# Turning a low-rank factor in f32r, and sums of operands made by accumulating transfers, in a Strassen-Winograd product on eight cores

## What was changed

G is split into its rounded part and its rest before it is turned, both as f32r, so that the turn is an f32r matmul with an f32r identity; after it one copy is left. The buffer for G is doubled. T1 is B11 as loaded, with B12 added by a transfer of GpSimd's queue that accumulates into SBUF; T4 is T2 with B21 added in the same way; S1 is A21 loaded again over A11, with A22 accumulated. B12 is loaded a second time for T1. The signs of the seeds follow. The order of P2, its banks and the order of the first late strip change too.

```diff
-P2_ORDER = [4, 5, 7, 6, 0, 1, 3, 2]
+P2_ORDER = [4, 7, 5, 6, 0, 1, 3, 2]
+P2_BANKS = [4, 7, 5, 6, 2, 4, 7, 5]
...
-        gt, _ = sb("gt", [P, GROUPS, RANK])
-        ident, _ = sb("ident", [P, P])
+        gt, _ = sb("gt", [P, 2, GROUPS, RANK], F32R)
+        ident_r, _ = sb("ident", [P, P], F32R)
...
-        LATE_ORDER = [[T2, T3, T4, T1, B22]] + [[T2, T1, B22, T3, T4]] * (STRIPS - 1)
+        LATE_ORDER = [[T2, T3, T1, T4, B22]] + [[T2, T1, B22, T3, T4]] * (STRIPS - 1)
...
+            sp.wait_ge(s_summed, sums_until(S3, 1))
+            sp.dma_start(a11, x_t[:, 0:KQ, H:TOK]).then_inc(s1_begun, 16)
...
-                for i in range(4):
+                for i in range(3):
                     load_quad(s, i)
...
+            def round_g(i):
+                act.wait_ge(product_done, STRIPS + i + 1)
...
+                nc.scalar.copy(gt_hi(i), three(p2_bank(i)[:, H:HX])).then_inc(gt_rounded, 1)
...
+            def copy_g(n):
                 t = g_tile(n)
                 act.wait_ge(g_turned, n + 1)
+                nc.scalar.copy(up[0:HALF, t * P:(t + 1) * P], turned[0:HALF, G_COLS]).then_inc(g_ready, 1)
...
+            def rest_g(i):
+                dve.wait_ge(gt_rounded, i + 1)
+                rest(gt_lo(i), p2_bank(i)[:, H:HX], gt[:, i % 2, 1], gt_ready)
...
             def sum_g(s):
...
+                nc.vector.tensor_tensor(gt_hi(n), three(b), three(p5), ALU.add).then_inc(odd_rounded, 1)
+                dve.wait_ge(odd_rounded, s + 1)
+                nc.vector.tensor_tensor(g_part[:], b, gt[:, n % 2, 1].bitcast(F32), ALU.subtract).then_inc(odd_parted, 1)
+                dve.wait_ge(odd_parted, s + 1)
+                nc.vector.tensor_tensor(gt_lo(n), g_part[:], p5, ALU.add).then_inc(gt_ready, 1)
...
-                to, p, r = ((b11, b12, b11), (t2, b22, b11), (b12, b12, b22), (b21, b21, t2))[i]
-                nc.vector.tensor_tensor(to, p, r, ALU.subtract).then_inc(t_summed, 1)
+                to, p, r, op = ((t2, b22, t1, ALU.subtract), (b12, b12, b22, ALU.subtract))[i - 1]
+                nc.vector.tensor_tensor(to, p, r, op).then_inc(t_summed, 1)
...
             for s in range(STRIPS):
+                q = quads[s % 2]
+                pool.wait_ge(quad_landed[s % 2][0], 16 * (s // 2 + 1))
+                if 2 * s < KQ:
+                    for tile in range(2):
+                        at_ = q[:, 0, (2 * s + tile) % KQ]
+                        nc.gpsimd.tensor_tensor(at_, at_, ident, ALU.add).then_inc(t1_diagonal_added, 1)
+                    pool.wait_ge(t1_diagonal_added, 2 * (s + 1))
+                pool.dma_start(q[:, 0], w_t[quad_chunk(s, 1)], accum_op=ALU.add).then_inc(t1_summed, 16)
+                i = 1 if 2 * s < KQ else 2
+                at_ = q[:, i, (2 * s + 1) % KQ]
+                pool.wait_ge(quad_landed[s % 2][i], 16 * (s // 2 + 1))
+                nc.gpsimd.tensor_tensor(at_, at_, ident, ALU.add).then_inc(quad_diagonal_added, 1)
+                if s == 0:
+                    pool.wait_ge(s1_begun, 16)
+                    pool.dma_start(a11, x_t[:, KQ:KC, H:TOK], accum_op=ALU.add).then_inc(s1_summed, 16)
+                t4 = late_raw(s, T4)
+                pool.wait_ge(t_ready, late_nth(s, T2) + 1)
+                if 2 * s >= KQ:
+                    at_ = t4[:, 2 * s % KQ]
+                    nc.gpsimd.tensor_tensor(at_, at_, ident, ALU.add).then_inc(t4_diagonal_added, 1)
+                    pool.wait_ge(t4_diagonal_added, s - KQ // 2 + 1)
+                pool.dma_start(t4, w_t[quad_chunk(s, 3)], accum_op=ALU.add).then_inc(t4_summed, 16)
...
             def turn_g(n):
-                pe.wait_ge(gt_ready, n + 1)
+                pe.wait_ge(gt_ready, n + 2)
...
-                nc.tensor.matmul(turned[0:HALF, G_COLS], gt[:].rearrange("p g r -> p (g r)"), ident[:],
-                                 start=True, stop=True).then_inc(g_turned, 1)
+                nc.tensor.matmul(turned[0:HALF, G_COLS], gt_all(n), ident_r[:], start=True, stop=True
+                                 ).then_inc(g_turned, 1)
```

More of the change, by code:

```diff
@@ L124, in two_adapter_layers @@
         ops_a12 = at("ops_a12", xa12_at, [P, 2, 2, KQ, P], F32R)
+        g_part = at("g_part", xa12_at + 4 * 2 * 2 * KQ * P, [P, RANK])
         quads1 = at("quads1", x_raw_at, [P, 4, KQ, P])
         ops_x = at("ops_x", x_raw_at + 4 * KQ * TOK, [P, 2, 2, KQ, P], F32R)
+        ident = ident_r[:].bitcast(F32)
         scale = up_raw[:, DIM:DIM + 1]
@@ L159, in two_adapter_layers @@
         x22_landed = [sem(f"x22_landed{u}") for u in range(UNITS)]
+        s1_begun = sem("s1_begun")
+        s1_summed = sem("s1_summed")
         first_landed = sem("first_landed")
         raw_landed = [sem(f"raw_landed{i}") for i in range(RAW)]
-        quad_landed = [[sem(f"quad_landed{g}_{i}") for i in range(4)] for g in range(2)]
+        quad_landed = [[sem(f"quad_landed{g}_{i}") for i in range(3)] for g in range(2)]
         first_diagonal_added = sem("first_diagonal_added")
@@ L168, in two_adapter_layers @@
         quad_diagonal_added = sem("quad_diagonal_added")
+        t4_diagonal_added = sem("t4_diagonal_added")
+        t4_summed = sem("t4_summed")
+        t1_diagonal_added = sem("t1_diagonal_added")
+        t1_summed = sem("t1_summed")
         a11_rounded = sem("a11_rounded")
@@ L201, in two_adapter_layers @@
         p1_seeded = sem("p1_seeded")
+        gt_rounded = sem("gt_rounded")
         gt_ready = sem("gt_ready")
+        odd_rounded = sem("odd_rounded")
+        odd_parted = sem("odd_parted")
         g_turned = sem("g_turned")
-        g_rounded = sem("g_rounded")
         g_ready = sem("g_ready")
@@ L250, in early_bank, with p2_bank, c11_until @@
         def early_bank(j):
-            return banks[4 + EARLY[j][1] % FIRST]
+            which, s = EARLY[j]
+            return banks[4 + s % FIRST] if which == 1 else p2_bank(P2_ORDER.index(s))
+        def p2_bank(i):
+            return banks[P2_BANKS[i]]
+        def c11_until(bank):
+            return max(i for i in range(STRIPS) if P2_BANKS[i] == bank) + 1
         def raw_wait(engine, j):
@@ L258, in two_adapter_layers @@
         S_OPERANDS = [(xs3, a21), (xs2, a22), (xs1, a11), (xs4, a12)]
-        SUM_ORDER = [(i, half) for i in range(4) for half in range(2)]
+        SUM_ORDER = [(i, half) for i in (S3, S2, S4) for half in range(2)]
         def sums_until(i, half):
@@ L281, in late_raw, with quad_diagonals @@
             q = quads[s % 2]
-            return (t2_raw(s), q[:, 0], q[:, 2], q[:, 1], q[:, 3])[i]
-        def t2_raw(s):
-            return w_raw[:, s % 2] if s else x_raw[:, 0:KQ, H:H + P]
+            return (q[:, 3], q[:, 0], q[:, 2], q[:, 1], q[:, 3])[i]
+        def quad_diagonals(s):
+            return s + 1
         def late_nth(s, i):
@@ L303, in two_adapter_layers, with gt_hi, gt_lo, gt_all @@
         G_COLS = slice(3 * P, 4 * P)
+        def gt_hi(n):
+            return gt[:, n % 2, 1:GROUPS]
+        def gt_lo(n):
+            return gt[:, n % 2, 0]
+        def gt_all(n):
+            return gt[:, n % 2].rearrange("p g r -> p (g r)")
+        def three(cols):
+            return cols.unsqueeze(1).to_broadcast([P, GROUPS - 1, RANK])
         block = ctx.enter_context(nc.Block())
@@ L325, in load_quads @@
                     sp.wait_ge(s_ready, 2 * (S1 + 1))
-                    sp.wait_ge(t_ready, 1)
-                    sp.wait_ge(t_summed, 4)
                 else:
                     sp.wait_ge(t_ready, LATE * (s - 1))
-                for i in range(4):
+                for i in range(3):
                     load_quad(s, i)
             def load_quads_2():
-                for i, n in ((1, T3), (3, T4), (0, T1), (2, B22)):
+                for i, n in ((1, T3), (0, T1), (2, B22)):
                     sp.wait_ge(t_ready, late_nth(0, n) + 1)
@@ L485, in round_z1, with round_c @@
                                ).then_inc(z1_rounded[half], 1)
+            def round_c():
+                act.wait_ge(z_done[0], 1)
+                nc.scalar.copy(gt_hi(0), three(z_banks[0][:, H:HX])).then_inc(c_rounded, 1)
             def copy_c():
[L489 to L493, removed]
                 act.wait_ge(c_turned, 1)
-                nc.scalar.copy(cross[:, HALF:P], turned[0:HALF, 0:HALF]).then_inc(c_rounded, 1)
+                nc.scalar.copy(cross[:, HALF:P], turned[0:HALF, 0:HALF]).then_inc(c_ready, 1)
             def save_p1(s):
@@ L527, in seed_p1 @@
                 s = P2_ORDER[i]
-                act.wait_ge(c11_staged, i - FIRST + 1)
-                nc.scalar.copy(banks[4 + s][:, 0:HX], u2[:, s]).then_inc(p1_seeded, 1)
+                if i > FIRST:
+                    act.wait_ge(c11_staged, i - FIRST)
+                nc.scalar.copy(p2_bank(i)[:, 0:HX], u2[:, s]).then_inc(p1_seeded, 1)
             def round_s(i, half):
@@ L533, in round_s @@
                 k = slice(half * KQ // 2, (half + 1) * KQ // 2)
-                act.wait_ge(s_summed, sums_until(i, half))
+                if i == S1:
```

(204 more changed lines are left out.)

39 lines of the change are left out of this document (13 added, 26 removed).

## The program it belongs to

```python
# x: (8, 512, 2048); one adapter of each layer per batch, rank 16
Bx  = einsum('bni,bri->bnr', x, B0[id0])
x   = x + einsum('bnr,bor->bno', Bx, A0[id0])            # layer 0, scaling 1.0
low = einsum('bsi,bri->bsr', x, a1[id1])
x   = x + einsum('bsi,oi->bso', x, weight) + bias \
        + scale[id1] * einsum('bsr,bor->bso', low, b1[id1])   # layer 1
```

## The kernel as it stood

| what | value |
|---|---|
| time, median of 3 runs | 209.35 us (209.19 to 209.49) |
| the profiled execution's own time | 208.39 us |
| its span, slowest core | 206.6 us (cores 203.8 to 206.6) |
| TensorE busy | 199.5 us (97%), 1503 matmuls |
| VectorE busy | 150.2 us (73%) |
| ScalarE busy | 104.5 us (51%) |
| GpSimd busy | 22.8 us (11%) |
| DMA | 34.73 MB, 168 GB/s in the mean |
| TensorE share of the chain that ended last | 46%, VectorE 2%, ScalarE 1% |

### One profiled run, no edit

The page is one execution under the profiler, slowest core; times in us unless marked ns, Lnnn a source line. Parts: engine busy times, 40 slices in busy tenths (PEclk is TensorE's granted clock), DMA queues, the critical chain, the costliest instruction groups (busy, mean ns, idle before and its releaser), DMA issues.

```text
span 206.6 us, 3756 instructions; the slowest of 8 cores (203.8 to 206.6 us)
## 1 busy us (share of the span) xinstructions
PE 199.5 (97%) x1503; PEld 190.4 (92%) x1503; DVE 150.2 (73%) x176; ACT 104.5 (51%) x175; POOL 22.8 (11%) x30
## 2 busy tenths in 40 slices
PE   7959999999999999999999999999999999999994
PEld 5749999999989899999998999999999999999994
DVE  1446677879999979879797996687686686684201
ACT  2356495496739757574275453633633633633010
POOL 4020000314200000304011002020030030000000
PEclk9996999999999999999999999999999999999999
DMA  3999999939970007993085492870960860100102
GB/s 56 286 308 233 257 325 318 299 135 247 292 305 26 29 25 162 267 371 117 6 263 216 91 319 77 218 269 0 228 257 0 262 225 25 51 3 25 49 5 76
DMA packets 16465, 34.73 MB, mean 168 GB/s; under 512 B 1952, under 2 KB 10144, under 8 KB 16384
## 3 DMA queue, kind: packets, MB, share of 16 engines
q1 hardware_dynamic: 16240, 33.58, 52.9%
q0 software_dynamic: 208, 0.92, 1.7%
HBM read 30.29 MB, written 4.19 MB: 167 GB/s over the span
## 4 chain that ended last, share of the span: by engine, by line
PE 46%; DVE 2%; ACT 1%; issue 1%; DVEq 0%
PE bank L1042 15%; PE bank L1044 14%; PE bank L1046 14%; PE bank L1094 1%; PE bank L1057 1%; DVE w_ops L737 1%; DVE quads L861 1%; DVE w_raw L861 1%; ACT w_ops L566 1%; ACT stage L603 0%; ACT bank L575 0%; ACT ops_a L566 0%; DVEq L811 0%
## 5 line engine op out<-in xcount | busy, mean ns | idle before, releaser
L1042 PE MATMUL bank<-xa,w_ops 128*128 128x272 f32 (+1 forms) x152 | 44.6, 293 | 0.2 <-ACT bank L591 0.2
L1044 PE MATMUL bank<-xa,w_ops 128*128 128x272 f32 (+1 forms) x152 | 43.7, 288 | 0.0
L1046 PE MATMUL bank<-xa,w_ops 128*128 128x272 f32 (+1 forms) x152 | 43.7, 287 | 0.0
L1042 PE MATMUL bank<-xs,w_ops 128*128 128x272 f32 (+1 forms) x112 | 32.5, 290 | 0.4 <-ACT bank L575 0.4
L1046 PE MATMUL bank<-xs,w_ops 128*128 128x272 f32 (+1 forms) x112 | 32.0, 286 | 0.0
L1044 PE MATMUL bank<-xs,w_ops 128*128 128x272 f32 (+1 forms) x112 | 32.0, 286 | 0.0
L1042 PEld LDWEIGHTS bank<-xa,w_ops 128*128 128x128 f32 x152 | 28.8, 190 | 1.4 <-issue 0.9
L1044 PEld LDWEIGHTS bank<-xa,w_ops 128*128 128x128 f32 x152 | 29.0, 191 | 0.0
L1046 PEld LDWEIGHTS bank<-xa,w_ops 128*128 128x128 f32 x152 | 28.8, 189 | 0.0
L1036 POOL TENSOR_TENSOR quads<-quads,ident 128x128 f32<-128x128 f32 x16 | 14.7, 926 | 106.7 <-DMA quads<-w_t 106.7
L1042 PEld LDWEIGHTS bank<-xs,w_ops 128*128 128x128 f32 x112 | 21.2, 189 | 1.3 <-issue 0.7
(11 more groups left out here) (130 smaller groups left out, 449.8 us busy)
## 6 DMA issues: line engine op xcount, KB each, us to landing
quads<-w_t SPq DMA_DIRECT2D x32, 512.0 KB, 8.2
w_raw<-w_t SPq DMA_DIRECT2D x12, 512.0 KB, 10.0
x_raw<-x_t SPq DMA_DIRECT2D x16, 256.0 KB, 10.4
out_t<-stage SPq DMA_DIRECT2D x32, 128.0 KB, 6.5
raw_s<-w_t SPq DMA_DIRECT2D x3, 512.0 KB, 8.6
first_raw<-w_t SPq DMA_DIRECT2D x1, 512.0 KB, 5.6
ids<-ids_in SPq DMA_DIRECT2D x1, 4.5 KB, 1.7
ids_up<-ids_in SPq DMA_DIRECT2D x1, 2.2 KB, 6.7
```

What stands on the lines that cost most here:

```text
L1042: nc.tensor.matmul(bank_[:, at_], op[:, 0, k], x_op[:, k, 0, at_], start=fresh and k == 0, stop=False, skip_group_check=not fresh)
L1044: nc.tensor.matmul(bank_[:, at_], op[:, 0, k], x_op[:, k, 1, at_], start=False, stop=False, skip_group_check=not fresh)
L1046: return nc.tensor.matmul(bank_[:, at_], op[:, 1, k], x_op[:, k, 0, at_], start=False, stop=stop and k == KQ - 1, skip_group_check=not fresh)
```

## Timing with the edit

Slower: a run takes 1.8% more time than it did.

The changed kernel takes 212.61 us (median of 4 runs, 212.53 to 215.12), the one before 209.42 us beside it. The ratio is 1.0179 with a 95% interval of 1.0103 to 1.0255: slower by 1.8%. The profiled execution took 212.56 us; its slowest core is core 2, the others span from 205.4 us up. Now and then an execution is in a slower state, for the most part with one die at a lower granted clock; the ratios here leave such executions out, the medians hold them.

What follows compares the result with a forecast made beforehand. TensorE, busy for 199.5 of 206.6 us, was taken to bound the kernel. From 209.35 us, 6.5 us came off for shorter turns and 1.3 us was added for new waits: about 204.2 us, range 201.0 to 208.0.

Steps and rivals of the forecast that it cites:

- The cost of a turn: Turns of G and c on TensorE: 0.56 us each in fp32, 0.12 to 0.24 as one f32r matmul.
- 6.5 us of this lie on the path: TensorE's 17 turns: 0.32 to 0.44 us saved each, 5.4 to 7.5 us in all, 6.5 taken off the time.
- The steady chain through the two buffers: Quad buffers: load, diagonal adds, two accumulating transfers, sums and rounds in series, 32.3 us against about 31 for two strips.
- VectorE's shorter work counted at nothing: VectorE loses two of four T sums per strip, 1.23 us each; not the bound, so nothing counted.
- 1 to 2 us of new waits: Entry to strip 1 and after: one more transfer before T2 brings these waits; 1.3 us in the sum.
- the loads of strip 1 could start earlier: Entry to strip 1: one more transfer stands before T2, though its loads can start earlier; no size given.
- The transfer was priced at 8.2 us: Accumulating transfers in the chain: each assumed to take 8.2 us, as a load does.
- T2 was ready only 1.1 us before its use: Entry to strip 1, called the tightest place: T2 ready at 91.8 us and used at 92.9.

## Afterwards

### Why the prediction was wrong

The forecast was 204.2 us; the change is slower by 1.8%, 212.61 us. The main cause is one accumulating transfer at the entry to strip 1, the second of eight strips of the weight. T1 and T2 are sums of weight quarters (B11, B12, B22), and the strip's first product needs T2, which is made from T1. The transfer that adds B12 into T1 stands in series between the load of B11 and the sum T2. On the slowest core it took 10.2 us, T2 was ready at 98.4 us where it had been at 91.8, TensorE stood still for 7.0 us, and its clock was granted at 0.50 for most of the following 6 us. With that single sum given back to VectorE, and the fifteen other T transfers left in place, the kernel took 208.17 us, and the ratio to the kernel before went from 1.0179 to 0.9918.

- **The cost of a turn: right.** A turn is the matmul with the identity that turns a tile of the low-rank factor G. The prediction put one at 0.56 us in fp32 and 0.12 to 0.24 in f32r. The trace after shows 0.11, so 17 turns take about 7.6 us less of TensorE (17 x 0.45).
- **That 6.5 us of this lie on the path: wrong.** The argument was that TensorE is 97% busy, so that work taken out shortens the time. Nine of the seventeen turns stand ahead of a wait whose end is set by transfers, and are for the most part lost in it: with the fp32 turns put back the changed kernel became 3.65 us slower, which is about eight turns. And in the kernel before, f32r turns by themselves gave 2.6 us: VectorE and ScalarE had little slack at several places, and TensorE then waited for them there (1.4, 1.4 and 1.0 us at three places where it had hardly waited). A busy share of 97% told of TensorE's work; it did not tell how little slack the other engines had.
- **The steady chain through the two buffers: right in its outcome.** The prediction held a chain of load, sums and two accumulating transfers, 32.3 us, against about 31 us of two strips for nearly even. After the entry the strips follow each other every 15.1 us, and on the slowest core TensorE waits for nothing from 98.5 us on. The length of the chain itself was not measured; of its terms, an accumulating transfer took 8.1 us in the median, where 8.2 was assumed.
- **VectorE's shorter work counted at nothing: wrong.** Giving all eight T1 sums back to VectorE cost 1.8 us against giving back strip 1's alone, so fewer sums on VectorE are worth time in the other strips, though TensorE has the larger busy share.
- **"I put 1 to 2 us of new waits" at the entry to strip 1: the failed step.** It measured 7.0 us and 2.2 us of low clock. Three things were mis-sized. It was said that the loads of strip 1 could start earlier; they wait for the token sum S1 to be split, and were issued at 76.4 us where they had been at 76.7. The transfer was priced at 8.2 us, the median of plain loads; on the eight cores it took 8.8 to 11.4, 10.2 on the slowest, because it shares the transfer engines with loads of strip 2 that nobody needs yet. With those loads held back it landed in 5.4 to 7.0 us (but the time fell by only 0.7 us, as strip 2's operands then came late). And the prediction itself had read from the trace that T2 was ready only 1.1 us before its use; nine shorter turns bring the use forward by up to 4 us, so a chain longer by 8 to 10 us had no slack to go into. That subtraction was not made.
- **How much each is worth.** As an estimate on the medians: 6.5 us taken for turns that gave 2.6 is 3.9 us, and 4.4 us for the one transfer, where 1.3 us of new waits were allowed, is 3.1 us, together 7.0 of the 8.4 us by which the forecast missed. If the turns are put at the 3.65 us that they give in the changed kernel, it is 6.0.
- **The clock: not in the sum.** After the 7.0 us of idling the granted clock of the slowest core was 0.50, and 24 matmuls cost some 2.2 us more.

The Trainium skill, page "DMA: Bandwidth & Descriptors", section "Queues, rings and completion order", says that a transfer engine takes turns between the queues that have work for it. With strip 2's loads held back 8.8 to 11.4 us became 5.4 to 7.0, which fits; the taking of turns itself no run here shows.

The Trainium skill, page "TensorE: Matmul & The Clock Gate", section "HAM oscillation — how this bites in real kernels", describes products that start at the lower clock after each wait for a transfer. The trace agrees here: 0.50 of the clock after the wait of 7.0 us, and 1.00 in the same place once the wait was 1.4 us.

What stays open: with strip 1's T1 given back, 208.17 us still lie some 6 us above what 17 shorter turns were expected to give (209.69 - 7.6 = 202.1). Most of that was never to be had: the kernel before with f32r turns and nothing else has a ratio of 0.9896 to the kernel before, and this one 0.9918, a difference within the intervals (0.9844 to 0.9949 and 0.9868 to 0.9967). So beside the turns and strip 1's T1, the rest of the change (the other transfers, the new orders of P2 and of the first late strip) shows neither gain nor loss in sum. Its parts were not undone by themselves, S1 by a transfer and the new orders among them. T1 of strip 0 by VectorE as well makes the wait at strip 0 even on all cores (1.3 us), but no gain in time is shown.

### What to carry to other kernels

Before pricing a shorter step on a busy engine, find the next point where that engine must wait for a chain that starts elsewhere: what is saved ahead of it can be lost there, and the slack is what the trace shows less what is saved. In this kernel a sum moved from VectorE to an accumulating transfer paid in steady state, where it runs a strip ahead (seven T1 sums together 1.8 us), and was dear at an entry, where load, transfer and sum stand in series (one sum 4.4 us). Such a transfer should be priced with the loads that run beside it; and holding those back helps little if something downstream waits for them in program order, as here (0.7 us).

### What the runs showed of the hardware

An fp32 turn of 128 columns between f32r products cost 0.56 us and an f32r one 0.11, about as much as a product step of 256 columns (0.12). The accumulating transfer of 512 KB at the entry to strip 1 landed in 5.4 to 7.0 us with the next strip's loads held back and in 8.8 to 11.4 us beside three of these, 512 KB each. Over the whole changed kernel the median is 8.1 us, near that of a plain load of 512 KB (8.2 us before, 6.6 after). One of 1 MB took 14.4 us on the slowest core. After the waits of 3.9 to 7.0 us at that entry the granted clock fell to 0.50 for a time on all eight cores.
